# Token weights by a copying transfer and expert weights split during the attention, in a transformer layer with 64 experts

### Which function is being tuned?

```python
x = layernorm(x + attention(x))                  # T = 4096 tokens, D = 128
shared = silu(xf @ Ws_up) @ Ws_down              # F = 64
aff = xf @ centroids.T                           # E = 64
_, idx = top_k(aff + expert_biases, 8)
w = sigmoid(take(aff, idx));  w = w / (sum(w) + 1e-8)
cw = zeros(T, E).at[arange(T)[:, None], idx].add(w)
h = silu(einsum('td,edf->etf', xf, W_up))
routed = einsum('etd,te->td', einsum('etf,efd->etd', h, W_down), cw)
x = layernorm(x + shared + routed)
```

### What was edited?

The selection matmul and its constant are gone. The token weights stay float32: they are transposed, written to DRAM (`cw_dram`), and for each pair one transfer reads two rows of them back, each copied over 64 partitions, into one of three buffers of 1 MB (`cb`). GpSimd cuts all 33 sets of weights once, during the attention, one set every six steps, and they go to DRAM (`w_dram`); in the expert stage a set comes back by one transfer and ScalarE rounds both of its parts into one of three buffers (`w_two`). The shared expert's units come first in each half. The matmuls up use four banks in place of two. The loops of the expert stage are written out. The residual input is loaded and added some steps later, and a few early transfers change their order or queue.

```diff
+        w_raw = part_raw[:, 6144:7168].bitcast(f32).rearrange("p (a s) -> p a s", a=2)
+        w_cut = part_raw[:, 7168:9216].bitcast(f32).rearrange("p (a s) -> p a s", a=2)
+        w_in = part_raw[:, 6144:9216].bitcast(f32).rearrange("p (a s) -> p a s", a=3)
+        cw_t = sb("cw_t", [64, 2, 512])
+        cb = sb("cb", [128, 3, 2048])
+        w_two = sb("w_two", [128, 3, 512], f32r)
...
 # SyncE, in the attention
+                m = split_of_step(s, 0)
+                if m is not None:
+                    if m >= 2:
+                        sp.wait_ge(w_split, 2 * (m - 1))
+                    load_raw(m)
+                m = split_of_step(s, 5)
+                if m is not None:
+                    sp.wait_ge(w_split, 2 * (m + 1))
+                    sp.dma_start(w_dram[m, :, :], w_cut[:, m % 2, :]).then_inc(w_cut_out[m % 2], 16)
...
 # SyncE, for the expert stage (load_pair is gone)
+            def load_parts(n):
+                if n >= 3:
+                    sp.wait_ge(w_two_full, n - 2)
+                sp.dma_start(w_in[:, n % 3, :], w_dram[(n - 1) % W_SETS, :, :]
+                             ).then_inc(w_ld[n % 3], 16)
+
+            def load_weights_of_tokens(n):
+                half, p = divmod(n, E // 2)
+                if n >= 3:
+                    sp.wait_ge(hw_done, units_of_pairs(n - 2))
+                sp.dma_start(cb[:, n % 3, :],
+                             cw_dram[2 * p:2 * p + 2, 2048 * half:2048 * half + 2048].rearrange("(o e) t -> o e t", o=1)
+                             .to_broadcast([F, 2, 2048])).then_inc(cb_ld[n % 3], 16)
...
+            for n in range(3, 2 * W_SETS):
+                load_parts(n)
+                if n - 1 < E:
+                    load_weights_of_tokens(n - 1)
...
 # TensorE
+            def up(v):
+                half, p, q, n = unit(v)
+                w = v // 4
+                hi, lo = w_two[:, w % 3, 0:128], w_two[:, w % 3, 256:384]
                 if q == 0:
+                    pe.wait_ge(w_two_full, w + 1)
+                if v >= 4:
+                    pe.wait_ge(h_act, v - 3)
                 tok = half * (T // 2) + 512 * q
                 for m, (w, x) in enumerate(((hi, x_hi), (hi, x_lo), (lo, x_hi))):
-                    last = nc.tensor.matmul(ring_b[:, q % 2, :], w, x[:, tok:tok + 512], start=m == 0, stop=m == 2)
+                    last = nc.tensor.matmul(banks[:, v % 4, :], w, x[:, tok:tok + 512], start=m == 0, stop=m == 2)
                 last.then_inc(h_full, 1)
-                if pair is not None:
-                    nc.tensor.matmul(ring_u[:, q % 2, :], w_sel[:, par, :], cw_t[:, tok:tok + 512],
-                                     start=True, stop=True).then_inc(cb_full, 1)
...
+            for v in range(UNITS + DOWN_LAG):
+                if v < UNITS:
+                    up(v)
+                q = v - (U_HALF + 1)
+                if 0 <= q < 4:
+                    finish(0, q)
+                if v >= DOWN_LAG:
+                    down(v - DOWN_LAG)
...
 # ScalarE
+            def round_parts(n):
+                act.wait_ge(w_ld[n % 3], 16 * (n // 3 + 1))
+                if n >= 3:
+                    act.wait_ge(dn_done, 4 * (n - 2))
+                nc.scalar.copy(w_two[:, n % 3, :], w_in[:, n % 3, :]).then_inc(w_two_full, 1)
+
+            round_parts(0)
+            round_parts(1)
+            for v in range(UNITS + 1):
+                if v < UNITS:
+                    gate(v)
+                if v % 4 == 2 and v // 4 + 2 < 2 * W_SETS:
+                    round_parts(v // 4 + 2)
+                if v:
+                    high(v - 1)
...
 # VectorE
-                    dve.wait_ge(cb_full, cb + 1)
-                    nc.vector.tensor_tensor(hid_w[:, q % 2, :], ring_u[:, q % 2, :], hid[:, q % 2, :], ALU.mult
+                    if q == 0:
+                        dve.wait_ge(cb_ld[n % 3], 16 * (n // 3 + 1))
+                    nc.vector.tensor_tensor(hid_w[:, v % 2, :], cb[:, n % 3, 512 * q:512 * q + 512], hid[:, v % 2, :],
+                                            ALU.mult).then_inc(hw_done, 1)
...
 # GpSimd, in the attention at step s, after the step's own product (split_pair is gone)
+            def split_weights(m):
+                pool.wait_ge(raw_ld[m % 2], 32 * (m // 2 + 1))
+                if m >= 2:
+                    pool.wait_ge(w_cut_out[m % 2], 16 * (m // 2))
+                raw_up = w_raw[:, m % 2, 0:128].rearrange("p (e f) -> p f e", e=2)
+                high_up = w_cut[:, m % 2, 0:128].rearrange("p (f e) -> p f e", e=2)
+                low_up = w_cut[:, m % 2, 256:384].rearrange("p (f e) -> p f e", e=2)
+                raw_down, high_down = w_raw[:, m % 2, 128:256], w_cut[:, m % 2, 128:256]
+                nc.gpsimd.tensor_copy(high_up.bitcast(f32r), raw_up).then_inc(w_high, 1)
+                nc.gpsimd.tensor_copy(high_down.bitcast(f32r), raw_down).then_inc(w_high, 1)
+                pool.wait_ge(w_high, 2 * m + 2)
+                nc.gpsimd.tensor_tensor(low_up, raw_up, high_up, ALU.subtract).then_inc(w_split, 1)
+                nc.gpsimd.tensor_tensor(w_cut[:, m % 2, 384:512], raw_down, high_down, ALU.subtract).then_inc(w_split, 1)
```

More of the change, by code:

```diff
@@ L73, in host_constants @@
     corr = slopes[:, None, None].astype(np.float64) * (BETA - dist)
[L74 to L77, removed]
     return {
@@ L108, in build @@
         k_dram = nc.dram_tensor("k_dram", [B, 2, HG, HD, NPART, HG, 512], bf16)
+        cw_dram = nc.dram_tensor("cw_dram", [E, T], f32)
+        w_dram = nc.dram_tensor("w_dram", [E // 2 + 1, 128, 512], f32)
         u_dram = nc.dram_tensor("u_dram", [NJ, 128, 512], f32)
@@ L221, in build @@
         parts_out = [sem("q_parts_out"), sem("k_parts_out")]
+        part_6_out = sem("part_6_out")
         v_full = sem("v_full")
@@ L265, in build @@
         cw_done = sem("cw_done")
-        cw_hi_done = sem("cw_hi_done")
-        pool_chain = sem("pool_chain")
-        cw_split = sem("cw_split")
+        cw_out = [sem("cw_out0"), sem("cw_out1")]
+        cb_ld = [sem(f"cb_ld{i}") for i in range(3)]
         cwt_full = sem("cwt_full")
         cwt_sb = sem("cwt_sb")
[L271 to L274, removed]
+        raw_ld = [sem("raw_ld0"), sem("raw_ld1")]
+        w_high = sem("w_high")
         w_split = sem("w_split")
-        ws_split = sem("ws_split")
+        w_cut_out = [sem("w_cut_out0"), sem("w_cut_out1")]
+        w_two_full = sem("w_two_full")
+        w_ld = [sem(f"w_ld{i}") for i in range(3)]
         h_full = sem("h_full")
         h_act = sem("h_act")
-        cb_full = sem("cb_full")
         hw_done = sem("hw_done")
@@ L287, in build, with unit, split_of_step, units_of_pairs @@
         out_done = sem("out_done")
-        waited_pool = sem("waited_pool")
         block = ctx.enter_context(nc.Block())
         U_HALF = (E // 2 + 1) * 4
+        UNITS = 2 * U_HALF
         DOWN_LAG = 3
+        def unit(v):
+            half, r = divmod(v, U_HALF)
+            return half, r // 4 - 1, r % 4, half * (E // 2) + r // 4 - 1
+        W_SETS = E // 2 + 1
+        W_FIRST, W_EVERY = 18, 6
+        def split_of_step(s, after):
+            m, r = divmod(s - W_FIRST - after, W_EVERY)
+            return m if r == 0 and 0 <= m < W_SETS else None
+        def units_of_pairs(n):
+            return 0 if n <= 0 else (n - 1) // (E // 2) * U_HALF + ((n - 1) % (E // 2) + 2) * 4
         TILES = 32 * NG
@@ L446, in load_corr, with load_raw @@
                              ).then_inc(corr_ld[h], 16)
+            def load_raw(m):
+                src = a["w_pairs"][m, :, :] if m < E // 2 else a["w_shared"]
+                sp.dma_start(w_raw[:, m % 2, 0:128], src[:, 0:128]).then_inc(raw_ld[m % 2], 16)
+                sp.dma_start(w_raw[:, m % 2, 128:256], src[:, 128:256].rearrange("(e f) n -> f e n", e=2)
+                             ).then_inc(raw_ld[m % 2], 16)
             def max_rows_in(j):
@@ L492, in _ @@
                     part_to_dram(j, c)
-                if c < 2:
-                    load_x_t(2 + c)
+                if c == 0:
+                    load_x_t(2)
             for j in range(2):
@@ L502, in _ @@
                 load_k(0, 1, i, 2, NVER, stacked[0])
+            load_x_t(3)
             sp.wait_ge(stacked[0], stacked_count(0))
@@ L514, in _ @@
                     part_to_dram(j, c)
-            for j in range(4, 6):
+            load_rows(1)
+            for x in range(LOADS):
+                load_piece(1, x)
+            sp.wait_ge(st_free, b_entry["max", 0] + 1)
+            max_rows_in(0)
+            for j in (4, 5, 7):
                 sp.wait_ge(low_p, j - 3)
@@ L519, in _ @@
                     part_to_dram(j, c)
[L520 to L524, removed]
             sp.wait_ge(v_taken, 2 * B)
@@ L541, in _ @@
                     load_late()
-                if 16 <= s < 16 + N_CHUNK:
-                    c = s - 16
+                if s % 4 == 3 and 19 <= s < 19 + 4 * N_CHUNK:
+                    c = (s - 19) // 4
                     if c == 0:
```

(245 more changed lines are left out.)

26 lines of the change are left out of this document (3 added, 23 removed).

### What did one profiled run look like?

The page is one execution under the profiler, slowest core; times in us unless marked ns, Lnnn a source line. Parts: engine busy times, 40 slices in busy tenths (PEclk is TensorE's granted clock), DMA queues, the critical chain, the costliest instruction groups (busy, mean ns, idle before and its releaser), DMA issues. The chain is left out here.

```text
span 1238.2 us, 25605 instructions
## 1 busy us (share of the span) xinstructions
PE 1133.5 (92%) x7816; PEld 576.3 (47%) x7816; DVE 1035.9 (84%) x1996; ACT 920.0 (74%) x1741; POOL 408.5 (33%) x587
## 2 busy tenths in 40 slices
PE   6559899999999999999999865899999989999995
PEld 3213333333333333333333333577777756777773
DVE  3659899999999999999999629677877788887777
ACT  6338788888888888888888855666666667666665
POOL 3512262333323332333323234233333322333330
PEclk9769899999999999999999988899999999999997
DMA  6652623332333323232321010010010100000011
GB/s 174 200 145 72 154 74 93 83 87 79 92 86 86 85 75 94 78 99 75 88 69 33 27 34 1 16 27 26 22 26 26 26 11 27 22 26 26 26 55 34
DMA packets 74199, 79.88 MB, mean 65 GB/s; under 512 B 27636, under 2 KB 59252, under 8 KB 73588
## 3 DMA queue, kind: packets, MB, share of 16 engines
q1 hardware_dynamic: 72380, 77.16, 23.3%
q10 hardware_dynamic: 1728, 1.57, 0.4%
HBM read 60.87 MB, written 17.04 MB: 63 GB/s over the span
## 5 line engine op out<-in xcount | busy, mean ns | idle before, releaser
L1119 DVE CUSTOM_DVE_ANT_0 junk<-ring_a,corr_add_sb 128x1024 bf16<-128x1024 f32 x512 | 602.2, 1218 | 53.1 <-PE ring_a L656 32.5
L972 ACT ACTIVATE probs<-banks 128x512 f32<-128x512 f32 x1024 | 537.3, 604 | 104.2 <-PE banks L686 103.7
L1389 POOL TENSOR_TENSOR probs<-probs,corr_mul_sb 128x256 f32<-128x256 f32 x256 | 186.6, 729 | 453.5 <-ACT probs L972 452.9
L686 PE MATMUL banks<-stack 60*128 60x128 bf16 (+3 forms) x1792 | 317.4, 291 | 11.4 <-DMA stack<-max_rows 6.3
L702 PE MATMUL banks<-probs,v_stage 128*32 128x512 f32 x2048 | 275.7, 611 | 2.6
L686 PEld LDWEIGHTS banks<-stack 60*128 60x128 bf16 x1792 | 129.8, 95 | 290.1 <-ACT probs L972 254.4
L1035 ACT ACTIVATE hid<-banks 128x512 f32<-128x512 f32 x264 | 157.9, 598 | 131.2 <-PE banks L831 131.2
L1277 DVE TENSOR_TENSOR hid_w<-banks,hid 128x512 f32<-128x512 f32 x256 | 177.3, 693 | 87.3 <-ACT hid L1035 83.2
L643 PE MATMUL ring_a<-stack 58*128 58x512 bf16 x512 | 201.5, 395 | 27.9 <-DMA stack<-k_dram 14.7
L656 PE MATMUL ring_a<-stack 58*128 58x128 bf16 (+2 forms) x1280 | 203.4, 257 | 0.0
L1282 DVE TENSOR_TENSOR hid_lo<-hid_w,hid_hi 128x512 fp32r<-128x512 f32 x264 | 182.7, 692 | 0.1
(11 more groups left out here) (120 smaller groups left out, 899.7 us busy)
## 6 DMA issues: line engine op xcount, KB each, us to landing
stack<-k_dram SPq DMA_DIRECT2D x94, 96.0 KB
stack<-k_dram SPq DMA_DIRECT2D x31, 288.0 KB
u_dram<-part_raw SPq DMA_DIRECT2D x32, 256.0 KB, 2.3
w_raw<-in_w_pairs SPq DMA_DIRECT2D x64, 128.0 KB, 2.0
stack<-q_dram SPq DMA_DIRECT2D x30, 192.0 KB
stack<-q_dram SPq DMA_DIRECT2D x90, 64.0 KB
corr_add_sb<-in_corr_add SPq DMA_DIRECT2D x64, 64.0 KB, 2.8
stack<-in_k_rows SPq DMA_DIRECT2D x32, 120.0 KB
```

The costliest lines, as they stand in the source:

```text
L686: last = nc.tensor.matmul(banks[:, entry % 3, 128 * lo:128 * lo + width], stack[64 * kh:64 * kh + ROWS_B, n % 3, kc:kc + 128], stack[64 * ...
L972: nc.scalar.activation(probs[:, s % NP_SLOTS, i, :], banks[:, b_entry["st", s, i] % 3, :], ACT.Exp).then_inc(st_free, 1)
L1119: nc.vector.tensor_tensor_reduce(out=junk[:, entry % 2, :], in0=ring_a[:, entry % 2, :], in1=corr_add[:, h, 896 - 128 * qt:896 - 128 * qt ...
L1389: nc.gpsimd.tensor_tensor(blk, blk, mul, ALU.mult).then_inc(diag_done, 1)
```

### How fast was the old version?

| | |
|---|---|
| time, median of 3 runs | 1,237.89 us (1,236.33 to 1,238.52) |
| the profiled execution: its time / its span | 1,239.95 us / 1,238.2 us |
| mean granted TensorE clock | 0.96 |
| busy: PE / DVE / ACT / POOL | 92% / 84% / 74% / 33% |
| expert stage, 790 to 1,000 us: PE / DVE / ACT / POOL busy | 209.6 / 166.5 / 143.8 / 74.7 us |
| start of its second half, 1,000 to 1,020 us | 15.7 / 17.3 / 13.2 / 2.8 us |
| between attention and expert stage, 734 to 790 us | 32.3 / 38.9 / 29.6 / 22.7 us |
| attention, 74 to 690 us | 597.3 / 580.3 / 519.4 / 202.9 us |
| transfers in the expert stage | 24 to 28 GB/s |

### What was expected?

TensorE, never idle in the expert stage's steady state, was to go from 1.63 to 1.39 us a unit, with VectorE's 1.32 the next bound; 60 - 5 - 8 - 2 + 3 = 48 us off 1,238 gave 1,190 us, range 1,174 to 1,225.

### Faster or slower?

Run time went up by 2.2%.

| | before | after |
|---|---|---|
| time, median of 4 runs | 1,237.22 us (1,236.33 to 1,238.52) | 1,264.53 us (1,262.38 to 1,265.85) |
| the profiled execution: its time / its span | 1,239.95 / 1,238.2 us | 1,265.85 / 1,264.0 us |

The changed kernel is slower: ratio 1.0218, 95% interval 1.0200 to 1.0236. The forecast was 1,190 us, with a range of 1,174 to 1,225.

A forecast was written before the change was run, and what follows sets the result against it.

The forecast's parts named there:

- if nothing else sets the pace: Expert stage: condition on the 60 us gain; VectorE's 1.32 us a unit was named as the next bound.
- The way to a slower kernel: Expert stage: copying transfers at only some 170 GB/s make a unit 1.85 us, the kernel 1,290 us; slower overall 0.11.
- The main gain: Expert stage, TensorE: 256 routed units without the selection matmul, 0.235 us less each, 60 us in all.
- The rounding of weights on ScalarE: Expert stage: some 0.5 us added in every fourth unit, mostly absorbed by three units of lag; 5 us charged.
- VectorE's sums at the start of the second half: Expert stage: residual sums, statistics and normalisations lose the slack that hid part of them; 8 us charged.
- GpSimd's splitting: Attention: splitting moves to where VectorE is full and GpSimd has gaps of some 2 us a step; 2 us charged.
- The routing stage: Between attention and expert stage: a cast and two GpSimd operations fewer at its tail, 3 us back.

### Why was the prediction wrong?

**The main cause.** The kernel is slower because, in the second half of the tokens, the expert weights of each set (the four units of one pair of experts, or of the shared one) are issued one set too late: they stand in SyncE's queue behind a wait for a token weights' buffer and then behind the 1 MB copy into it. With nothing but the second half's order of issue changed (and a surplus 1 MB load left out), the kernel took 1,187.6 us in place of 1,264.5, 4% less than the kernel before (interval 3.6% to 4.4%). With the first half made late as well, it took 1,338.9 us (one run). With the late wait kept, but each set's expert weights put ahead of the 1 MB copy, it took 1,188.1 us (one run).

**The step that failed** is the clause "if nothing else sets the pace" in the gain of 60 us for 256 units: in the second half the order of issue sets it, at 8.4 us a set in place of 5.8. The clause was checked against the engines' lengths and the bytes per second, never against the order in which one queue issues two kinds of transfers. The size of the loss follows from the first half of the kernel after: there a set's weights, issued at 902.90 us, land 5.1 us later, and ScalarE rounds them at 911.19, 3.2 us after that. In the second half they are issued one set, 5.8 us, later in relation to their use, so they miss it by 2.6 us; 5.8 and 2.6 are the 8.4 us that a set takes there. Thirty sets of 2.6 us are 78 us; the distance between 1,264.5 and 1,187.6 is 77. The rounding in the first half:

```profile
911.19 0.62 ACT L1075 CAST w_two<-part_raw 128x512 fp32r<-128x512 f32 x1
```

**The way to a slower kernel was named with the wrong mechanism.** The copying transfer was feared for its rate: it needed 225 GB/s, and at 170 GB/s four units were to take 7.4 us. (Both figures count 1.25 MB as 1,250 KB of 1,000 bytes; the 1,280 KB of 1,024 bytes that the page lists are 234 GB/s and 7.7 us.) It kept 230 GB/s in the first half, from 800 to 960 us, at a DMA share of 0.62, and 1 MB landed after 5.0 us. The time was lost to when the transfers were issued. The Trainium skill, "Perfetto Trace Analysis", section "DMA Instruction — HWDGE (DVE, Sync)", says that the DMA engines of this chip do not wait on semaphores themselves. The trace agrees: the wait is booked on SyncE's queue, 152.6 us in 21 waits from 1,040 to 1,220 us, and whatever stands behind it is not issued. The wait by itself is no loss: in the first half, from 800 to 960 us, the queue waits 123.8 us in 27 waits, and there the weights behind it still land 3.2 us ahead of their use. The waits of SyncE's queue, second half and then first half:

```profile
SPq L604 <- DVE hid_w L1306: 152.6, 21, 8.7
...
SPq L604 <- DVE hid_w L1306: 123.8, 27, 4.6
```

**The main gain was right**, 0.235 us for each of 256 units. A unit of six matmuls takes 1.40 us on TensorE, as the shared expert's units had shown with 1.39; before, it was 1.63. The first half fell from 215.2 to 192.4 us.

**The smaller terms** can be sized with the order put right, where the two halves together save 44.6 us; 60 - 5 - 8 = 47 were forecast. The rounding of weights on ScalarE costs more than the 5 us charged: a set takes 5.77 us against 4 x 1.39 = 5.56, which over 66 sets is 14 us. Some 11 of them are the rounding, which stands in front of the cast of the unit before, so that the matmuls down of that unit start 0.17 us late; the rest is the pace of 1.40 in place of 1.39. VectorE's sums at the start of the second half cost less than the 8 us charged: the second half is 11.5 us longer than the first, against 10.3 before, so 1 us more. 60 - 14 - 1 = 45. That this kernel's 1,187.6 us lie 2.4 us from the forecast of 1,190 is partly luck: the rounding cost 9 us more than charged, the sums 7 us less, and the expert stage begins 7.6 us earlier where 1 us was forecast.

**GpSimd's splitting** in the attention cost nothing visible, where 2 us were charged; no run separates it. GpSimd is busy 251.5 us from 74 to 690 us in place of 202.9, and the attention ends 8.1 us earlier than before (ScalarE's first table load after it at 717.16 us, before at 725.29). That gain was not forecast at all. It may come from the early transfers that changed their order: from 80 to 700 us, VectorE's wait for the first bias tables fell from 10.0 to 3.4 us, and TensorE's wait of 8.9 us for a stack of keys is gone. This was read from the two traces and not tested.

**The routing stage**, between the attention and the expert stage, was to gain 3 us and lost 1.4. Its last copies look like a smaller case of the same fault; this is ScalarE and SyncE's queue in the kernel after:

```profile
759.71 2.11 SPq L604 DMA_DIRECT2D cb<-cw_dram  x3
...
770.29 0.58 ACT L1048 COPY cw_t<-ring_a 64x512 f32<-64x512 f32 x1 [7.17 <-DMA cw_dram<-cw_t]
772.62 0.58 ACT L1048 COPY cw_t<-ring_a 64x512 f32<-64x512 f32 x1 [1.75 <-DMA cw_dram<-cw_t]
```

Three copies of 1 MB are issued ahead of the second half's token weights on their way to DRAM, and ScalarE waits 8.9 us for its buffers. What a better order there would give was not tried.

**The clock** fell in the second half, to 0.89 from 1,040 to 1,170 us, where TensorE had idled between sets; in it matmuls follow one another after 0.43 us in places, at the lower level of 1.2 GHz, in place of 0.23. It is a consequence: with the order put right and TensorE full, the granted clock is 1.00 from 1,040 to 1,150 us.

### What carries over to other kernels?

When transfers of different kinds share a queue, write down for each one which event the queue stands at just ahead of it, and compare that moment plus the landing time with the moment of use, in every phase of the program; an index that shifts by one between phases (here the shared expert at the head of each half) moves a transfer by a whole round. Here a ring of waits showed itself as a stretch in which no engine was full (TensorE busy 0.78 of it) and the DMA share was 0.42. Small transfers that an engine needs soon go ahead of large ones that have rounds to spare.

### What did the runs show of the hardware?

A transfer of 256 KB landed after 5.1 us when it was issued 0.56 us behind one of 1 MB on the same queue, and after 2.6 us when it was issued ahead of it; the 1 MB then took 5.8 us in place of 5.0. Copies that read two rows of 8 KB and write each to 64 partitions, with the weights beside them, held 227 to 230 GB/s for 110 us and more at a DMA share of 0.61 to 0.62.
